# Two gated chunks of the head norm, moved on VectorE from behind the tile scores into the cluster curve of the step before

## The diff under test

`gate_centered` of chunks 0 and 1 no longer runs behind the tile scores. It runs at the end of the body before, inside the cluster curve: chunk 0 ahead of link 7 and chunk 1 ahead of link 9 (links count from 0). The tile scores stay where they were. In the one body that has a head norm but no tile scores, the two stay where they were. Chunks 2 and 3, and the orders of all other engines, are unchanged.

```diff
@@ -1400,7 +1400,7 @@
                 a, h, e = (s.back(k) for k in (-1, 1, 2))
                 if do_end:
                     tile_scores(e)
-                if do_norm:
+                if do_norm and not do_end:
                     gate_centered(h, 0)
                     gate_centered(h, 1)
                 if do_proj and s.least >= 1:
@@ -1496,6 +1496,8 @@
                 if do_norm:
                     scores(h)
                     for k in range(CURVE_LINKS):
+                        if do_proj and k in (7, 9):
+                            gate_centered(s, {7: 0, 9: 1}[k])
                         curve_link(h, 0, k)
```

## What the kernel has to compute

```python
def attn(x):                                   # 16 heads of 32
    g, r, k, v = (mix(m, W, b) for m, W, b in ...)   # (m*x + (1-m)*x_shift) @ W.T + b
    kv = k * v
    acc = decay * acc + kv                     # scan over time
    rw = r * (acc + u * kv)
    ln = (rw - mean) * rsqrt(var + EPS)        # per head
    return (sigmoid(g) * ln) @ Wo.T + bo

def ffn(x):
    cluster_idx = argmax(_calibrate(x @ cluster_sigs.T))     # 8 clusters, curve with 8 knots
    sel_gates = _calibrate(x @ sigs.T)[cluster_idx]          # 8 of the 64 tiles
    tile_idx = cluster_idx * 8 + argmax(sel_gates)
    comp = tanh(gelu(x @ w1 + b1) @ w2 + b2)
    mag = spline(comp, tile_idx)
    y = x + mag * directions[tile_idx] * output_scale
    return layernorm(y) * gamma + beta

x = x + layernorm(attn(layernorm(x)))
x = x + layernorm(ffn(layernorm(x)))
```

## Baseline

| | |
|---|---|
| time, median of 3 runs | 2702.34 us (2701.25 to 2702.55) |
| the profiled execution's own time | 2702.57 us |
| its span | 2700.8 us |
| granted TensorE clock, mean | 0.981 |
| TensorE matmul busy | 2561.0 us, 95% |
| TensorE weight load busy | 2033.2 us, 75% |
| VectorE busy | 2221.8 us, 82% |
| ScalarE busy | 1823.5 us, 68% |
| GpSimd busy | 666.6 us, 25% |
| chain that ended last | PE 64%, DVE 23%, issue 6%, ACT 5%, POOL 1% |

### Profiler output for the unedited kernel

How to read it: one execution, slowest core, us unless ns; L and a number is a source line. 1 busy time by engine, 2 the same in 40 slices (tenths; PEclk the granted TensorE clock), 3 DMA queues, 4 the chain that set the end, 5 groups by cost and what they waited for, 6 DMA issues and landing times.

```text
span 2700.8 us, 37073 instructions
## 1 busy us (share of the span) xinstructions
PE 2561.0 (95%) x12356; PEld 2033.2 (75%) x12356; DVE 2221.8 (82%) x4125; ACT 1823.5 (68%) x3735; POOL 666.6 (25%) x496
## 2 busy tenths in 40 slices
PE   5799999999999999999999999999999999999974
PEld 4577877777877777877777777777787777787753
DVE  6678888889888889888889888889888888888864
ACT  6467766677766676766676766676766667776554
POOL 2102322212322221322221322221332221232221
PEclk9899999999999999999999999999999999999986
DMA  7334434444434444534444444444444444443310
GB/s 278 125 125 156 156 125 148 141 137 153 162 121 155 141 141 141 172 123 150 136 139 145 167 135 147 140 134 148 156 148 133 141 141 141 156 156 110 125 63 31
DMA packets 93649, 380.77 MB, mean 141 GB/s; under 512 B 7058, under 2 KB 7698, under 8 KB 60948
## 3 DMA queue, kind: packets, MB, share of 16 engines
q1 hardware_dynamic: 93460, 378.41, 41.2%
HBM read 336.44 MB, written 41.94 MB: 140 GB/s over the span
## 4 chain that ended last, share of the span: by engine, by line
PE 64%; DVE 23%; issue 6%; ACT 5%; POOL 1%; DMA 0%; DVEq 0%; SPq 0%; ACTq 0%; POOLq 0%
PE proj_ps L935 14%; PE proj_ps L937 12%; PE proj_ps L936 12%; DVE mix_lo L1208 4%; PE turn_ps L895 3%; DVE raw_mix L1201 3%; PE head_ps L958 2%; PE head_ps L1094 2%; PE head_ps L1095 2%; PE head_ps L1096 2%; DVE tg L1248 2%; PE turn_ps L1095 2%; PE turn_ps L1096 2%; PE turn_ps L1094 2%; ACT mix_hi L586 2%
## 5 line engine op out<-in xcount | busy, mean ns | idle before, releaser
L935 PE MATMUL proj_ps<-mix_hi,w_slot 128*128 128x512 f32 x2048 | 858.8, 419 | 23.4 <-POOL mix_lo L480 10.3
L937 PE MATMUL proj_ps<-mix_hi,w_slot 128*128 128x512 f32 x2048 | 810.6, 396 | 0.0
L936 PE MATMUL proj_ps<-mix_lo,w_slot 128*128 128x512 f32 x2048 | 809.8, 395 | 0.0
L487 POOL TENSOR_TENSOR head_rs<-head_ve,mhalf 128x64 f32<-128x64 f32 x32 | 337.6, 10549 | 940.3 <-DVE head_ve L1252 940.3
L935 PEld LDWEIGHTS proj_ps<-mix_hi,w_slot 128*128 128x128 f32 x2048 | 386.9, 189 | 113.7 <-DVE va L1234 20.7
L937 PEld LDWEIGHTS proj_ps<-mix_hi,w_slot 128*128 128x128 f32 x2048 | 385.0, 188 | 93.4
L936 PEld LDWEIGHTS proj_ps<-mix_lo,w_slot 128*128 128x128 f32 x2048 | 387.1, 189 | 81.6 <-issue 7.9
L1201 DVE SCALAR_TENSOR_TENSOR raw_mix<-dx,vec,xnT 128x512 f32<-128x512 f32 x512 | 354.7, 750 | 3.4 <-POOL mix_lo L480 2.3
L586 ACT ACTIVATE mix_hi<-raw_mix 128x1024 fp32r<-128x1024 f32 x256 | 266.5, 1056 | 89.8 <-DVE raw_mix L1201 85.8
L1208 DVE TENSOR_TENSOR mix_lo<-raw_mix,mix_hi 128x1024 fp32r<-128x1024 f32 x252 | 297.2, 1220 | 29.8 <-ACT mix_hi L586 28.8
L462 POOL TENSOR_TENSOR rs_e<-ve_e,mhalf 128x2 f32<-128x2 f32 x64 | 65.1, 1018 | 628.0 <-ACT ve_e L569 628.0
(11 more groups left out here) (184 smaller groups left out, 5058.2 us busy)
## 6 DMA issues: line engine op xcount, KB each, us to landing
w_slot<-w_stream SPq DMA_DIRECT2D x250, 1024.0 KB, 5.0
xa<-x SPq DMA_DIRECT2D x32, 1024.0 KB, 5.5
x<-x SPq DMA_DIRECT2D x32, 1024.0 KB, 5.5
out<-x SPq DMA_DIRECT2D x32, 1024.0 KB, 8.6
w_stream<-w_slot SPq DMA_DIRECT2D x2, 2048.0 KB, 9.9
w_plain<-w_proj SPq DMA_DIRECT2D x3, 1024.0 KB, 7.3
w_stream<-o_hi SPq DMA_DIRECT2D x2, 1024.0 KB, 4.5
w_stream<-o_lo SPq DMA_DIRECT2D x2, 1024.0 KB, 5.2
```

Of the source, the lines that this page charges most:

```text
L487: pool.tensor_tensor(head_rs[:].rearrange("p g h -> p (g h)"), head_ve[:], mhalf[:], ALU.pow).then_inc(head_rs_done, 1)
L935: pe.matmul(proj_ps[m][:], weight[:, m, 0, cols], hi, start=(c == 0), stop=False)
L936: pe.matmul(proj_ps[m][:], weight[:, m, 0, cols], lo, start=False, stop=False)
L937: last = pe.matmul(proj_ps[m][:], weight[:, m, 1, cols], hi, start=False, stop=(c == C - 1))
```

## On the chip

Faster: a run takes 1.5% less time than it did.

The changed kernel takes 2662.17 us (median of 4, 2661.27 to 2663.58) against 2702.45 us (median of 4): a ratio of 0.985, 95% interval 0.9838 to 0.9863. That is 40.3 us less; between the two profiled executions the span fell from 2700.8 to 2661.8 us, by 39.0 us.

The account below looks back on a forecast made before the run. TensorE, busy for 95% of the span, was taken to bound the kernel. From 2702.3 us, 31 x 1.2 = 37 us of stops came off, with 3 us given back: 2668 us, between 2662 and 2686.

Parts of the forecast that it names:

- The main cause: Boundary of two bodies: TensorE idles awaiting VectorE's gated product, 37.3 us in 31 waits; moving both products removes the whole wait.
- the price of a stop: TensorE's stop at each boundary of two bodies: about 1.2 us, its listed wait, so 31 x 1.2 = 37 us saved.
- The 3 us taken off for other waits: Part of the 37 us saving expected to be given back in other waits, which are not named: 3 us.
- One reading: Before centring chunk 2, TensorE has finished the first V chunk and waits for VectorE's second gated chunk, about 1.2 us each.
- VectorE's slack: VectorE's tile scores end 1.3 us later, covered by 2.35 us of low parts behind them that need no tile score.
- the later work: VectorE ahead of the spline waits for TensorE's results, 158.7 us in total, so its later work moves forward with TensorE.
- The head variance: On VectorE, may not move: reached at 1407.56 only when the chunks of mix R are done.
- The way to the other side: Squares late for links 7 and 9 stall VectorE's curve; tile choice and K low parts slip 0.3 us; near 2710 us; slower 0.04.

## Review

### Why the prediction was nearly right, and where it fell short

**The main cause was named rightly.** The prediction said that TensorE bounds the kernel and yet stops once in every body, because VectorE frees the PSUM bank for the third centring matmul only behind the tile scores, and that moving two products ahead of them would take that stop away. The listed wait fell from 37.3 us in 31 stops (30 of 1.16 us, one of 2.52 us) to 0.6 us in one, and the time by 40.3 us, from 2702.45 to 2662.17 us. Two other ways to remove the same stop gave the same time: the products right behind the curve but ahead of the tile scores, 2662.78 us, and VectorE left alone with TensorE doing another V chunk first, 2661.34 us. The stop of TensorE is thus shown to be the cause, and VectorE's own order is shown not to be needed for it.

**The term that was mis-sized is the price of a stop.** The prediction priced the stops at their listed waits, 31 times 1.2 us, took off 3 us, and forecast 2668 us, between 2662 and 2686. The measured 2662.17 us lies at the very edge of that range: taken as the ratio 0.985 of the 2702.3 us that the sum began from, it is 2661.8 us, just outside. A stop costs more than its row: the body became 1.40 us shorter (40.46 us over 29 bodies) where the row says 1.16 us. Of the missing 0.24 us, 0.16 us is overlap between matmuls, each shown 0.39 us long at a spacing of 0.235 us, which is lost when no matmul follows. The other 0.08 us is in the four centring matmuls, which took 1.96 us behind the stop and 1.88 us without it. It goes with the late loading of their weights, behind the release of the bank: with the products right behind the curve the release came only just in time, no stop was listed, and they took 1.95 us. With only the first of the two products moved, a stop listed at 0.73 us lengthened the body by 0.97 us against the changed kernel, again 0.24 us.

The account of the spans closes. The 30 short stops were worth 41.8 us (40.5 us in the 29 bodies and 1.3 us ahead of them) where the sum had 37 us for them and for the 2.52 us of the last stop, in the run-out, which bought nothing. Off this go 1.3 us that came back in the run-out, where the prediction had 3 us, and 1.55 us by which the start happened to be slower in the profiled execution: 39.0 us. The medians, 40.3 us apart, have 6 us more than the forecast of 34.

The Trainium skill, page "TensorE: Matmul & The Clock Gate", section "Step-by-step: what each phase is for", says that the end of one matmul overlaps the start of the next, and that one standing alone cannot hide it. By that rule a stop costs its idle time and the lost overlap; the trace agrees, with 0.16 us, which depends on where the profile puts the modelled end of a matmul.

**The 3 us taken off for other waits were a guess.** In the steady bodies nothing came back: TensorE's other listed waits come once or twice in the whole kernel, and none of them grew but the one for the one-hot rows. Only the run-out gave back 1.3 us. There TensorE has no V chunk, the product ahead of link 7 of the cluster curve stalls VectorE for 1.11 us, and TensorE waits 3.03 us for the one-hot rows from VectorE.

**One reading was wrong, without effect on this sum.** The prediction let TensorE wait for the second gated product before centring chunk 2, the third. It waits for the first (they count from 0); the second frees the bank of chunk 3. The description of the kernel before puts both on that one wait too. The code says otherwise (centring chunk m waits until m - 1 products are done), and the run with only the first product moved shows it: chunk 2 was centred at 1388.89 us, and the second product began at 1389.92. With both products moved the difference does not matter; with one moved the time was 2694.13 us, against 2703.39 us of the kernel before in the runs beside it, so each of the two holds TensorE in turn, and only about 9 us of some 41 are had.

**VectorE's slack was judged rightly.** The prediction held that VectorE had room for the later tile scores. They ended 0.9 us later in the body (counted from the start of link 6 of the cluster curve, the 15 small operations on the scores: 4.07 and then 4.95 us), less than the 1.3 us forecast, and in the steady bodies TensorE never waited for it. VectorE's wait ahead of the spline fell from 158.7 to 133.0 us, by 0.8 us in each body, and the operation behind that wait came 1.38 us earlier by the same count (22.29 and then 20.91 us), so the later work did move forward with TensorE's. The head variance moved less (0.5 us), as was said. Only GpSimd waited for it (926.5 us in 32 waits, 940.3 us before), and in the steady bodies TensorE waited for nothing that follows from it.

**The way to the other side came about once, in the run-out.** It had the squares on ScalarE late for the moved products, and VectorE stalled in the curve in each body, for 2710 us. In the steady bodies there is no such stall: in the boundary shown the first product ran at once at the end of link 6 and link 7 followed it. VectorE's waits for squares are 6.7 us in 5 against 4.7 us in 4 before, and the fifth is the 1.11 us of the last body with a head norm, where VectorE's curve is what TensorE waits for and the stall came back in full. In a steady body a stall of about that size need not cost anything: with TensorE's order changed instead, VectorE stalled for squares, elsewhere in the body, for 0.89 us in the one shown and 36.3 us in all, and the time was still 2661.34 us.

### What to carry to other kernels

When the engine that bounds a kernel has the same short wait in every body, do not price it by the listed idle alone: on TensorE each stop cost 0.24 us on top of its row here. Ahead of a run, add what the shown length of its matmuls exceeds their spacing by (1.16 and 0.16 us, of the 1.40 us); behind it, compare the body's length between two fixed events with and without the stop. Then ask which buffer it waits for and which product frees that, product by product, and move all of them ahead of work that the bounding engine is not waiting for; moving one of two kept three quarters of the loss. Look at the first and last bodies by themselves: what is covered in the steady ones can be what the end waits for, as the 1.11 us stall was here. The stop can be filled from either side, by an earlier release or by other work of the waiting engine, and both gave the same time.

### What the runs showed of the hardware

In the changed kernel a VectorE operation that does not read the one just before it starts ahead of that one's shown end: link 9 starts at 1373.58 us, 0.08 us ahead of the end of the second product (1372.98 + 0.68), and link 7 0.08 us ahead of the end of the first. A dependent link starts 0.03 to 0.04 us behind the end of the link it reads. Interleaving the products with the links shortened VectorE's work from link 6 to the low parts from 5.18 to 4.87 us, and to 5.02 us with the products merely behind the curve. None of it reached the time (2662.17 and 2662.78 us), since VectorE was not what the body waited for.

From the shown end of a VectorE product whose PSUM bank TensorE needs next, to the weight load behind it, it took 0.11 us: in the kernel before, with the products right behind the curve, and with only one of them moved (1390.61 to 1390.72 us).
